# A transformer block in split fp32: the order of a root, a split and two weight loads in the projection stage

**Profiler page.** How to read it: one execution, slowest core, us unless ns; L and a number is a source line. 1 busy time by engine, 2 the same in 40 slices (tenths; PEclk the granted TensorE clock), 3 DMA queues, 4 the chain that set the end, 5 groups by cost and what they waited for, 6 DMA issues and landing times.

```text
span 2189.4 us, 30720 instructions
## 1 busy us (share of the span) xinstructions
PE 2137.5 (98%) x11326; PEld 1440.9 (66%) x11326; DVE 1284.6 (59%) x2872; ACT 928.9 (42%) x1780; POOL 954.3 (44%) x380
## 2 busy tenths in 40 slices
PE   6999999999999999999999999899999999999999
PEld 5888885454545545444545544687888888888887
DVE  4777876777777777777777756685312222122122
ACT  2111115565566656656566566435322222222222
POOL 2001007979889797997979784660000000000000
PEclk9999999999999999999999999999999999999999
DMA  6538347135252433635244224684201011011010
GB/s 231 211 138 295 130 154 193 36 93 122 65 131 55 109 73 70 142 69 118 56 96 98 69 69 127 204 316 153 76 31 58 1 58 58 1 58 47 11 39 20
DMA packets 129309, 223.28 MB, mean 102 GB/s; under 512 B 8574, under 2 KB 26054, under 8 KB 128968
## 3 DMA queue, kind: packets, MB, share of 16 engines
q1 hardware_dynamic: 108568, 180.43, 30.2%
q10 hardware_dynamic: 20592, 40.90, 5.0%
HBM read 146.31 MB, written 74.98 MB: 101 GB/s over the span
## 4 chain that ended last, share of the span: by engine, by line
PE 87%; DVE 5%; issue 2%; POOL 2%; DMA 2%; ACT 1%; SPq 0%; DVEq 0%; ACTq 0%; POOLq 0%; PEldq 0%
PE p_acc L1975 15%; PE m_hid L1961 15%; PE st L1445 12%; PE acc L860 12%; PE mx L1425 11%; PE o_ps L1462 11%; PE r_ps L1469 3%; PE p_acc L1940 3%; DVE part L1305 2%; POOL psum_k L1202 2%; DVE unused L1301 2%; PE r_ps L1483 1%; PE acc L836 1%; PE tp L824 1%; PE misc L814 1%
## 5 line engine op out<-in xcount | busy, mean ns | idle before, releaser
L1244 ACT ACTIVATE prob<-st 128x512 f32<-128x512 f32 (+3 forms) x1280 | 607.7, 544 | 385.5 <-PE st L1445 366.7
L1202 POOL TENSOR_TENSOR psum_k<-psum_k,prob 128x2048 f32<-128x2048 f32 (+1 forms) x150 | 662.8, 4419 | 20.0 <-ACT prob L1244 4.9
L1305 DVE TENSOR_REDUCE part<-mx 128x1 f32<-128x512 f32 x707 | 455.1, 684 | 83.3 <-PE mx L1425 81.8
L1445 PE MATMUL st<-q_st,k_st 98*128 98x512 f32 (+3 forms) x1280 | 484.0, 391 | 3.2 <-PE r_ps L1469 1.4
L1425 PE MATMUL mx<-k_st,qx_st 96*128 96x512 f32 (+3 forms) x1196 | 466.5, 406 | 13.9 <-DVE part L1305 3.5
L1862 DVE TENSOR_TENSOR m_g_lo<-m_g,m_g_hi 128x512 fp32r<-128x512 f32 x128 | 88.6, 692 | 477.2 <-ACT m_g_hi L1779 477.0
L1445 PEld LDWEIGHTS st<-q_st,k_st 98*128 98x128 f32 x1280 | 241.8, 189 | 184.9 <-issue 102.3
L1425 PEld LDWEIGHTS mx<-k_st,qx_st 96*128 96x128 f32 x1196 | 224.0, 189 | 168.2 <-DVE part L1305 101.4
L1301 DVE CUSTOM_DVE_ANT_0 unused<-mx,mask_row 128x512 bf16<-128x512 f32 (+2 forms) x489 | 228.1, 486 | 128.8 <-PE mx L1425 125.0
L1772 ACT ACTIVATE m_g<-m_hid,vcol 128x512 f32<-128x512 f32 x128 | 88.2, 689 | 469.1 <-PE m_hid L1961 469.1
L1462 PE MATMUL o_ps<-prob,v_sb 128*32 128x512 f32 (+3 forms) x2560 | 277.8, 539 | 0.8 <-POOL prob L1185 0.8
(11 more groups left out here) (186 smaller groups left out, 2576.0 us busy)
## 6 DMA issues: line engine op xcount, KB each, us to landing
k_st<-qk_scratch SPq DMA_DIRECT2D x96, 256.0 KB, 7.9
qx_st<-qk_scratch SPq DMA_DIRECT2D x96, 256.0 KB, 5.0
q_st<-qk_scratch SPq DMA_DIRECT2D x96, 256.0 KB
qk_scratch<-st_hi ACTq DMA_DIRECT2D x16, 1024.0 KB, 4.2
qk_scratch<-st_lo ACTq DMA_DIRECT2D x16, 1024.0 KB, 7.0
xs<-in_x_dram SPq DMA_DIRECT2D x8, 1024.0 KB, 9.1
v_sb<-v_scratch SPq DMA_DIRECT2D x8, 1024.0 KB, 16.1
o_scratch<-o_sb SPq DMA_DIRECT2D x32, 256.0 KB, 2.3
```

The costliest lines, as they stand in the source:

```text
L1202: nc.gpsimd.tensor_tensor(dst, src, prob[:, s % BUF, :, m:], ALU.add).then_inc(pool_added, 1)
L1244: nc.scalar.activation(prob[:, s % BUF, h, m:], st[n % RING][:, m:], ACT.Exp, scale=SCALE).then_inc(exp_done, 1)
L1305: nc.vector.tensor_reduce(most, bank[:, 0:w], AX.X, ALU.max).then_inc(mx_free, 1)
L1445: nc.tensor.matmul(st[n % RING][:, m:], k_st[u][0:MROWS, h, kt * P:(kt + 1) * P], q_st[0:MROWS, pos % 2, h, m:], start=True, stop=True).th ...
```

**Timings so far.**

| | us |
|---|---|
| time, median of 3 runs | 2193.76 (2191.98 to 2194.2) |
| time of the profiled execution | 2191.45 |
| its span | 2189.4 |
| PE busy | 2137.5 (98%) |
| DVE busy | 1284.6 (59%) |
| ACT busy | 928.9 (42%) |
| POOL busy | 954.3 (44%) |

**Task.**

```python
mod = jax.nn.silu(condition) @ Wada + bada
sh_a, sc_a, gt_a, sh_m, sc_m, gt_m = jnp.split(mod, 6, axis=1)
xn = _layernorm(x, g1, be1)
xm = xn * (1.0 + sc_a[:, None, :]) + sh_a[:, None, :]
x = x + gt_a[:, None, :] * _attention(xm, Wqkv, Wproj, bproj)   # causal, 16 heads of 32
xn = _layernorm(x, g2, be2)
xm = xn * (1.0 + sc_m[:, None, :]) + sh_m[:, None, :]
h = jax.nn.gelu(xm @ W1 + b1, approximate=False)                # 512 -> 2048
x = x + gt_m[:, None, :] * (h @ W2 + b2)                        # 2048 -> 512
```

**Change tried.** Three places of the projection stage change. On ScalarE the root of chunk 1 (`std(1)`) is taken ahead of the high parts of chunk 0's MLP input. On VectorE the low parts of that input move from step 0 to step 1, and the low parts of weight pieces 0 to 3 move from the end of steps 0 to 3, behind the norm, to steps 1 to 4, ahead of the norm. On the transfer queue the loads of weight pieces 6 and 7 are issued in step 6 and no longer in step 7, so ahead of the store of chunk 6's MLP input. No computation is added or removed.

```diff
@@ sync @@
                 if n + 1 < NCH:
                     store_x2(n + 1)
-                if n == NCH - 1:
+                if n == NCH - 2:
                     load_piece(6)
                     load_piece(7)
                 if n:
@@ scalar @@
             for n in range(NCH - 2):
                 for t in range(KT):
                     modulate(n, t)
+                std(n + 1)
                 if n == 0:
                     act.wait_ge(y_ready, KT + 2)
                     xm_high(0, y[:, 0, :, :])
-                std(n + 1)
                 if n + OB + 1 < NCH:
                     high(n + OB + 1)
                 if n < 4:
@@ vector @@
             for n in range(NCH - 2):
                 residual(n + 1)
                 statistics(n + 1)
-                if n == 0:
+                if n == 1:
                     xm_low(0, y[:, 0, :, :])
+                if 1 <= n < 5:
+                    weight_low(n - 1)
                 norm(n + 1)
-                if n < 4:
-                    weight_low(n)
             residual(NCH - 1)
```

**After the run.** The kernel needs nearly the same time, 0.28% less.

| | before | after |
|---|---|---|
| time, median of 13 runs, us | 2191.68 (2186.73 to 2196.84) | 2184.2 (2180.72 to 2190.59) |
| ratio after / before | | 0.9972, 95% interval 0.996 to 0.9984 |
| time of the profiled execution, us | 2191.45 | 2190.59 |
| its span, us | 2189.4 | 2188.5 |
| in it: projection begins, us | 1381.5 | 1387.7 |

The change makes the kernel faster: by 7.5 us between the medians, by 0.28% (0.0028 x 2191.68 = 6.1 us) by the ratio. The two profiled executions differ by less, since the one of after reached the projection 6.2 us later, in stages that the change doesn't touch.

A forecast was written before the change was run, and what follows sets the result against it. The prediction took TensorE to bound the kernel around the change. Gains of 2.80 + 2.23 + 3.7 + 1.93 = 10.7 us, less 1.5 us charged, left 9.2 us: 2184.5 us, range 2180 to 2190.

The forecast's parts named there:

- The 2.80 us wait for chunk 1's tiles: TensorE idle ahead of chunk 1's transposes; with the root first, VectorE's tiles start some 2.9 us sooner, winning 2.80 us.
- The 2.80 and the 2.23 us: TensorE's idle times ahead of chunk 1's transposes and of the next projection; both counted as gains in the sum.
- The residual's wait behind a weight's low part: Before the next projection, TensorE waits 2.23 us for a residual addition behind a weight's low part; claimed to go.
- The clock, 3.7 us back in full: TensorE's granted clock averages 0.61 between the breaks, costing 2.6 to 5.1 us on work; 3.7 us taken as gain.
- 1.5 us charged for chunk 2's later norm: Chunk 2's norm stands behind 2.50 + 2.17 us of split work and may meet GpSimd; 1.5 us loss.
- 1.93 us for the two loads: Early in the MLP, requesting two weight pieces sooner removes TensorE's 1.93 us wait, where ScalarE's rescaling stood behind a piece.
- The forecast's slower case: Chunk 2's tiles late by 4.7 plus 4 us, clock falls longer, 14 us given back, near 2198 us; slower 0.04.

**Why the prediction was right, and where a step of it was wrong.**

The forecast was 2184.5 us, 9.2 us below the old median, with 0.79 on faster by over 0.2%. Measured were 2184.2 us, 7.5 us below the median of before taken beside it, a ratio of 0.9972 (0.996 to 0.9984). Direction and size were right; the account behind them was partly wrong, and errors on both sides made up for each other. That the level came out within 0.3 us is luck: the forecast started from a median of 3 runs, 2193.76 us, which lay 2.1 us above that of 13, and the gain itself was 7.5 us (6.1 by the ratio) in place of 9.2.

The main cause of the gain is the place of the weights' low parts on VectorE. At the end of a step they waited for a high part that ScalarE makes behind a transfer, and the residual addition, which frees TensorE's accumulator, stood behind them. These rows of ScalarE in the kernel before show the root of chunk 1, then an idle time of 6.03 us until the attention output of a later chunk had arrived, and that chunk's high parts, behind which the weight's high part came:

```profile
1401.97 0.19 ACT L1754 ACTIVATE p_sd<-p_ve 128x4 f32<-128x4 f32 x1
1408.19 2.19 ACT L1750 ACTIVATE o_hi<-o_in 128x512 fp32r<-128x512 f32 x4 [6.03 <-DMA o_in<-o_scratch]
```

With this part of the change alone the projection took 94.8 in place of 100.2 us and the kernel 2187.2 against 2191.68 us. With it alone undone the projection took 99.8 us, against 96.0 with the whole change. The second cause is the two loads: undone alone, they lengthened the MLP stretch from 704.8 to 708.0 us and the kernel from 2184.2 to 2187.12 us. The two parts, 4.5 and 2.9 us, add up to 7.4 of the 7.5 us; each of them is uncertain by 2.5 us or more, so the fit is closer than the times warrant. The other two moves, of the root and of the MLP input's low parts, added nothing that shows: with them and the weights' low parts moved, and the loads left, the kernel took 2187.12 us, with the weights' low parts moved alone 2187.2. No run moves the weights' low parts and the loads and nothing else; that these two make up the whole gain is a sum over separate runs.

- *The 2.80 us wait for chunk 1's tiles was credited to the earlier root: wrong.* With the root alone put back the kernel took 2184.46 us, the same, and TensorE had no wait for these tiles, since the move of the MLP input's low parts is enough to have them in time, though by some 0.15 us only. In the kernel before, the root was ready at 1402.16 us, before VectorE was through with those low parts (1402.95): VectorE's own list held the tiles back, not the root.
- *The 2.80 and the 2.23 us were summed as two gains: wrong.* The wait for the tiles hid part of the wait for the residual. With root and MLP input moved but the weights' low parts not, the first wait was gone and the second was 5.09 us, the sum of both. Removing the first is worth next to nothing by itself: the projection took 99.8 us in place of 100.2. And where the weights' low parts alone were moved, the first wait stayed, at 2.75 us, in the kernel with the shortest projection of those that do all the work.
- *The residual's wait behind a weight's low part: right,* and the same order also took away two later waits, of 0.84 and 0.63 us in the trace before, which the sum left out.
- *The clock, 3.7 us back in full: too much.* The busy time of the projection's matmuls was 92.53 us before and 88.95 us in a run at full clock, so 3.6 us were lost on work, as estimated. The changed kernel's profiled execution was at 90.33 us: it got back 2.2 us and lost the rest at chunk 2. The other runs fit this: the mean granted clock of a whole execution was 0.9971 over the changed kernel's 13 runs and 0.9959 over 35 runs of the kernel before, and 0.0012 x 2190 = 2.6 us is the estimate of what that is worth. How much is lost varies between executions: with the same projection order and only the loads undone, the busy time was 88.87 us at a clock of 1.00.
- *1.5 us charged for chunk 2's later norm: too little.* The new wait for its tiles was 2.85 us, with about 1.4 us of clock behind it. The causes named, split work ahead of the norm and a meeting with GpSimd, were right, but the meeting came at another place: not the four tiles were drawn out (1.91 us) but the five root steps, 5.0 in place of 1.0 us. With GpSimd's bias addition of chunk 3 cut to 4 columns they took 1.0 us, this wait vanished, and the kernel took 2180.04 us. The split work had its share: with the weights' low parts moved alone, the root steps were drawn out as much, and this wait was 0.51 us. Putting the norm of chunk 2 ahead of the split work is no way out: the low parts then ran beside GpSimd, took 6.84 us in place of 3.59 and held the next residual addition, TensorE waited 5.39 us, and the kernel took 2187.45 us. A second new wait, 1.15 us for ScalarE's rescaling ahead of chunk 1's later transposes, wasn't foreseen.
- *1.93 us for the two loads: right in kind, too small.* A later wait of 0.48 us for the GELU went as well (0.73 us with the loads alone undone), and 0.7 us of busy time (701.32 to 700.63 us); together about 3 us.

The forecast's slower case, chunk 2's tiles late by nearly 9 us with a long slow clock, didn't come: the tiles were late, but by 2.85 us.

On the drawn-out root steps the Trainium skill, page "SBUF — State Buffer", section "Who interferes with whom", says that a VectorE instruction with two SBUF inputs contends with a GpSimd instruction that reads SBUF. By the same page of the Trainium skill, section "Summary: rules for kernel authors", the second of the two to issue is blocked until the first finishes. The traces agree: a multiplication of two 128x4 inputs took 1.21 us beside GpSimd's tiles of 1.26 us (5.03 us for four) and 0.16 us alone, while the residual addition with one input in PSUM took 2.47 to 2.52 us for four tiles, beside GpSimd or not. Steps with one tensor input behaved in both ways here: the reciprocal took 0.16 us beside GpSimd, the step that multiplies by a constant and adds another 1.22 us.

**What to carry to other kernels.**

Waits that stand in a row on one engine aren't a sum of gains: before crediting the first, ask what the second becomes when the first is gone. The piece of work to move is the one that waits for something slow and has urgent work behind it in the same in-order list; put it behind work that surely outlasts its wait. Keep chains of short dependent VectorE steps out of the time in which GpSimd streams tiles, since each link can wait for nearly a whole GpSimd tile (1.05 to 1.22 us of 1.26 here).

**What the hardware showed that was not expected.**

- Four of VectorE's five root steps on 128x4 took 0.16 to 0.17 us with GpSimd quiet and 1.05 to 1.22 us each beside its 128x512 tiles of 1.26 us, also the one with a single tensor input and constants (0.17 against 1.22 us); the first, a reciprocal, took 0.16 us beside GpSimd as well. GpSimd seems to have paid for the longer VectorE work rather than for these steps: its four tiles took 5.94 us where a weight's low part ran into them for 1.1 us, and 5.21 us where it did so for 0.3 us, beside root steps just as slow; with VectorE out of the way they took 5.03.
- Waits of nearly the same length were followed by different clocks: after a wait of 2.80 us and another of 2.23 us behind it the clock was at 1.2 GHz for some 10 us, after one of 2.85 us for 3.4 us, after waits of 2.75 us in one kernel and 3.22 us in another not at all. A clock loss seen in one execution is therefore a range and no fixed price. It also goes with most of the scatter of some 10 us between runs of one kernel: of 35 runs of the kernel before, those at a mean granted clock of 0.998 took 2186.49 to 2189.27 us and those at 0.993 took 2194.8 to 2199.09 us.
